# x in two column halves loaded by GpSimd, in odd tiles on 15 of 16 DMA engines: a field-pair projection on Trainium2

## Chip, cores and metric

The kernel runs on one core of one Trainium2 chip. The metric is the device time of one execution in microseconds (us); the time of a kernel is the median over its runs.

## The reference

The input `r_x` holds 2048 rows of 32 fields with 64 numbers each (fp32). For each of the 496 pairs of fields (i, j), i < j, field i is multiplied by that pair's own 64x64 matrix, and the result is multiplied element by element with field j:

```python
PAIRS = np.array(list(combinations(range(32), 2)), dtype=np.int32)
xi = x[:, PAIRS[:, 0], :]
xj = x[:, PAIRS[:, 1], :]
proj = jnp.einsum('bpd,pod->bpo', xi, W)      # W: 496 x 64 x 64
return proj * xj                              # 2048 x 496 x 64
```

The output has 2048 x 31744 numbers (260 MB); x has 2048 x 2048 (16.8 MB), and W some 8 MB.

## The kernel before, in words

**Tiles.** The 2048 rows are done in 16 tiles of 128 rows (`P`), a row to a partition. W stays in SBUF (`w_sb`) after the start. x of a tile stands in `x_sb[tile % 2]`, 128 rows of 2048 numbers (8 KB), one DMA for the whole tile. It is needed twice: turned (fields on the partitions) as the matmuls' weights, in `x_t`, and as it is, for the product with field j.

**A tile on TensorE (PE).** A tile has 21 steps (0 to 20, from `plan`). In each, `project` fills two halves of PSUM, `proj[b][0]` and `proj[b][1]`; b alternates. After step 9 (`TURN_BEFORE = 10`) stands the item "turn": PE waits until x of the *next* tile is there and turns it with 16 transposes (`turn`, L272); ScalarE (ACT) copies the result into `x_t` (L236).

**Out of PSUM.** VectorE (DVE) multiplies `proj[b][0]` with field j into the staging buffer (L338). For two steps of three (`pool_steps`) ACT copies `proj[b][1]` into the staging buffer (L260), and GpSimd (POOL) multiplies it there with field j (L221); the other halves are DVE's.

**Staging and stores.** There are four staging buffers (`staged[0]` to `staged[3]`, "slots", from `MERGED`): steps 0 to 3, 4 to 7, 8 to 13, 14 to 20. SyncE (SP) sends each to `out` with one DMA of 128 rows per tile (L191; in the first and the last tile in 11 smaller ones). A slot is written again only once its last store has landed (`slot_free`): DVE and ACT wait for that. The stores of slots 0 to 3 have 30208, 26112, 31488 and 39168 bytes in a row.

**The x load.** `load_x` stands in ACT's program ahead of item 3 (`LOAD_BEFORE`) of each tile from 1 to 14: after ACT's copies of steps 0 and 1 it loads x of the next tile (L245) into the buffer that the tile before has done with. In a tile, then, ACT issues the load at item 3 and PE needs it at item "turn" after step 9. The first two tiles of x are loaded by SP at the start (L195, L197, L205). All engines but PE have their programs written out for all 16 tiles; PE loops over pairs of tiles.

Of the kernel before, what the change touches and what calls it, by code (L numbers as in the profile page):

```python
# [9 lines left out]
P = 128  # L10
# [3 lines left out]
LOAD_BEFORE = 3  # L14
# [1 line left out]

MERGED = [[0, 1], [2, 3], [4, 5, 6], [7, 8, 9, 10]]

DMA_SCRATCH = 1024

def pair_index(i, j, fields):
# [49 lines left out]

def field_pair_project(nc, x, w, ident, out, fields, dim):
    batch = x.shape[0]
    tiles = batch // P
    steps, groups = plan(fields, dim)
    w_at, w_ends = w_columns(fields, dim)
# [9 lines left out]
    def items(tile):  # L88

        for n, item in enumerate(last_tile if tile.last else whole_tile):
            yield item, (1 + n) % 2, tile.number * per_tile + (1 + n) // 2

    pool_steps = [s for s in range(len(steps) - 1) if s % 3 != 2]
    group_of = {s: g for g, group in enumerate(groups) for s in group}

    def group_range(g):
        segments = [seg for s in groups[g] for unit in steps[s] for seg in unit]
        first = min(pair_index(i, j, fields) for i, j, _ in segments)  # L100
        assert sum(n for _, _, n in segments) == max(
            pair_index(i, j, fields) + n for i, j, n in segments) - first
        return first, sum(n for _, _, n in segments)
# [16 lines left out]
    def every_tile(emit):  # L120

        for t in range(tiles):
            emit(Tile(t, t % 2, t // 2, last=t == tiles - 1))

    def each_tile(eng, emit):

        emit(Tile(0, 0, 0))
        with eng.Fori(0, (tiles - 2) // 2) as t:
            emit(Tile(2 * t + 1, 1, t))
            emit(Tile(2 * t + 2, 0, t + 1))  # L130
        emit(Tile(tiles - 1, 1, tiles // 2 - 1, last=True))

    with ExitStack() as ctx:  # L133
        def sb(name, shape, dt=F32):
            return ctx.enter_context(nc.sbuf_tensor(name, shape, dt))

        def sem(name):
            return ctx.enter_context(nc.semaphore(name))
# [3 lines left out]
        x_sb = [sb(f"x_sb{h}", [P, fields * dim]) for h in range(2)]  # L142
# [7 lines left out]

        ident_loaded = sem("ident_loaded")
        x_first_loaded = [sem(f"x_first_loaded{h}") for h in range(2)]
        x_loaded = [sem(f"x_loaded{h}") for h in range(2)]
        w_loaded = [sem(f"w_loaded{c}") for c in range(len(w_cuts) - 1)]
        filled = [[sem(f"filled{b}{h}") for h in range(2)] for b in range(2)]
        emptied = [[sem(f"emptied{b}{h}") for h in range(2)] for b in range(2)]

        pool_scaled = [sem(f"pool_scaled{g}") for g in range(len(groups))]
# [14 lines left out]
        @block.sync  # L173
        def _(sp):
            def emit(tile):
                where = {item: (b, use) for item, b, use in items(tile)}
                fine = tile.first or tile.last
                for these in [[g] for g in range(len(groups))] if fine else MERGED:
                    k, g = slot_of[these[0]], these[-1]
                    first, n = group_range(these[0])[0], sum(group_range(h)[1] for h in these)  # L180

                    pooled = [h for h in these if any(s in pool_steps for s in groups[h])]
                    if pooled and these[0] == 0:
                        sp.wait_ge(pool_scaled[pooled[-1]], tile.number + 1)
                    b, use = where[groups[g][-1]]
                    sp.wait_ge(emptied[b][groups[g][-1] not in pool_steps], use + 1)
                    if pooled and these[0] > 0:
                        sp.wait_ge(pool_scaled[pooled[-1]], tile.number + 1)
                    at = (first - slot_range[k][0]) * dim  # L190
                    sp.dma_start(out[bass.ds(tile.number * P, P), first * dim:(first + n) * dim],  # L191
                                 staged[k][:, at:at + n * dim]).then_inc(stored[k], 16)

            half = fields * dim // 2
            sp.dma_start(x_sb[0][:, 0:half], x[0:P, 0:half]).then_inc(x_first_loaded[0], 16)  # L195
            sp.dma_start(w_sb[:, w_cuts[0]:w_cuts[1]], w[:, w_cuts[0]:w_cuts[1]]).then_inc(w_loaded[0], 16)  # L196
            sp.dma_start(x_sb[0][:, half:], x[0:P, half:]).then_inc(x_first_loaded[1], 16)  # L197
            for c in range(1, len(w_cuts) - 2):
                sp.dma_start(w_sb[:, w_cuts[c]:w_cuts[c + 1]], w[:, w_cuts[c]:w_cuts[c + 1]]  # L199
                             ).then_inc(w_loaded[c], 16)  # L200

            c = len(w_cuts) - 2
            sp.dma_start(w_sb[0:dim, w_cuts[c]:w_cuts[c + 1]], w[0:dim, w_cuts[c]:w_cuts[c + 1]]  # L203
                         ).then_inc(w_loaded[c], 16)
            sp.dma_start(x_sb[1][:], x[P:2 * P, :]).then_inc(x_loaded[1], 16)  # L205

            every_tile(emit)
            for k in range(slots):
                sp.wait_ge(stored[k], 16 * (tiles - 2 + 2 * len(MERGED[k])))

        @block.gpsimd
        def _(pool):
            def emit(tile):
                for item, b, use in items(tile):
                    if item not in pool_steps:
                        continue
                    for i, j, n in steps[item][1]:
                        product = staged_part(item, i, j, n)

                        pool.wait_ge(emptied[b][1], use + 1)  # L220
                        last = nc.gpsimd.tensor_tensor(  # L221
                            product, product, x_sb[tile.parity][:, j * dim:(j + n) * dim], ALU.mult)
                    g = group_of[item]
                    if item == max(s for s in groups[g] if s in pool_steps):
                        last.then_inc(pool_scaled[g], 1)

            every_tile(emit)

        @block.scalar
        def _(act):  # L230
            act.dma_start(ident_sb[:], ident).then_inc(ident_loaded, 16)

            def turned_out(b, use, to):
                for h in range(2):
                    act.wait_ge(filled[b][h], use + 1)
                    nc.scalar.activation(x_t[to][:, h * (UNIT // P):(h + 1) * (UNIT // P), :].rearrange(  # L236
                        "p k b -> p (k b)"), proj[b][h][:], ACT.Copy).then_inc(emptied[b][h], 1)

            def load_x(tile):

                _, b, use = list(items(Tile(tile.number - 1, 1 - tile.parity, None)))[-1]

                act.wait_ge(emptied[b][1], use + 1)
                act.wait_ge(pool_scaled[group_of[pool_steps[-1]]], tile.number)
                act.dma_start(x_sb[1 - tile.parity][:], x[bass.ds((tile.number + 1) * P, P), :]  # L245
                              ).then_inc(x_loaded[1 - tile.parity], 16)

            def emit(tile):
                for item, b, use in items(tile):
                    if item == LOAD_BEFORE and not tile.first and not tile.last:  # L250
                        load_x(tile)
                    if item == "turn":
                        turned_out(b, use, 1 - tile.parity)
                    elif item in pool_steps:
                        (i, j, n), = steps[item][1]
                        k = slot_of[group_of[item]]
                        if item == min(s for s in pool_steps if slot_of[group_of[s]] == k):
                            slot_free(act, tile, k)
                        act.wait_ge(filled[b][1], use + 1)  # L259
                        nc.scalar.activation(staged_part(item, i, j, n), proj[b][1][:, 0:n * dim],  # L260
                                             ACT.Copy).then_inc(emptied[b][1], 1)

            turned_out(0, 0, 0)
            every_tile(emit)

        @block.tensor
        def _(pe):
# [31 lines left out]
            def emit(tile):  # L299
                for item, b, use in items(tile):  # L300
                    if item == "turn":
                        pe.wait_ge(x_loaded[1 - tile.parity], 16 * tile.half + 16)
                        for h in range(2):
                            pe.wait_ge(emptied[b][h], use)
                            turn(b, 1 - tile.parity, h)
                    else:
                        project(tile, item, b, use)
# [67 lines left out]
```

## Time and profile before

| | |
|---|---|
| median of 3 runs | 684.77 us (684.7 to 685.42) |
| the profiled execution's own time | 684.55 us |
| its span (first to last instruction) | 682.7 us |
| busy in the span | PE 573.4 us, DVE 409.3, POOL 391.9, ACT 208.4 |
| moved by DMA | 285.20 MB, 418 GB/s on the mean |
| PE's waits for x (L272) | 71.2 us in 14 tiles |

The profile's page gives busy times, the span in 40 slices, the DMA queues (q1 is SP's, q10 is ACT's), a chain of waits followed back from the end, and groups of instructions by line. The trace behind it answers for any stretch of time: busy time, granted clock of PE, share of the 16 DMA engines' time, rate.

### The profile page before, as it was taken

Reading aid. Unit: us, or ns where it says so; the run is one execution under the profiler, and the core shown is the slowest. Engines: PE = TensorE matmul, PEld = TensorE weight load, DVE = VectorE, ACT = ScalarE, POOL = GpSimd, SP = SyncE. Lnnn points to the kernel's source line nnn. Section 1 sums busy time; section 2 is a strip of 40 time slices with the busy share of each in tenths; the row PEclk is TensorE's granted clock in tenths of the full one; section 3 lists DMA queues with packets and bytes.
Section 4 is the critical chain, followed back from the end, with each engine's and each line's share of the span. In section 5 each row is a group of like instructions: output and inputs, shape, how many; then the busy total and the mean of one; then the engine's idle time right before and its main releaser. Section 6 shows DMA issues by size and latency. Waiting matters only on the chain.

```text
span 682.7 us, 7003 instructions
## 1 busy us (share of the span) xinstructions
PE 573.4 (84%) x2704; PEld 363.3 (53%) x2704; DVE 409.3 (60%) x528; ACT 208.4 (31%) x257; POOL 391.9 (57%) x228
## 2 busy tenths in 40 slices
PE   6899989979799796988969889697996979979930
PEld 4565646546465564645646456464654646546520
DVE  1677775837567473764837638386583756837730
ACT  3334333323233333332323323233332323332300
POOL 1768674646566374674646836468464665647720
PEclk9999999989899898998989989899898989989975
DMA  8999999999999999999999999999999999999995
GB/s 336 386 426 425 439 438 423 434 436 428 432 432 431 432 428 436 435 427 428 431 427 429 428 404 410 428 421 407 426 426 424 422 415 429 399 439 419 421 421 233
DMA packets 15648, 285.20 MB, mean 418 GB/s; under 512 B 1744, under 2 KB 1872, under 8 KB 3856
## 3 DMA queue, kind: packets, MB, share of 16 engines
q1 hardware_dynamic: 13472, 270.28, 93.3%
q10 hardware_dynamic: 2160, 14.75, 5.1%
q8 instruction: 5, 0.08, 0.0%
q14 instruction: 11, 0.09, 0.0%
HBM read 24.97 MB, written 260.05 MB: 417 GB/s over the span
## 4 chain that ended last, share of the span: by engine, by line
PE 55%; DMA 37%; DVE 2%; SPq 1%; issue 1%; ACT 0%; DVEq 0%; ACTq 0%
PE proj L294 47%; DMA x_sb<-x_dram 37%; PE proj L272 7%; DVE staged L338 2%; SPq L199 1%; ACT staged L260 0%; SPq L203 0%; SPq L197 0%; SPq L196 0%; SPq L195 0%; DVEq L133 0%; ACTq L259 0%
## 5 line engine op out<-in xcount | busy, mean ns | idle before, releaser
L338 DVE TENSOR_TENSOR staged<-proj,x_sb 128x1024 f32<-128x1024 f32 (+7 forms) x528 | 409.3, 826 | 246.5 <-PE proj L294 210.8
L221 POOL TENSOR_TENSOR staged<-staged,x_sb 128x1024 f32<-128x1024 f32 (+4 forms) x224 | 391.7, 1755 | 261.4 <-ACT staged L260 258.4
L294 PE MATMUL proj<-w_sb,x_t 64*128 64x512 f32 (+7 forms) x2432 | 518.7, 533 | 3.6 <-DVE staged L338 2.1
L294 PEld LDWEIGHTS proj<-w_sb,x_t 64*128 64x128 f32 x2432 | 313.1, 188 | 204.3 <-issue 121.6
L260 ACT ACTIVATE staged<-proj 128x1024 f32<-128x1024 f32 (+4 forms) x224 | 174.6, 787 | 356.5 <-PE proj L294 329.1
L272 PE MATMUL proj<-ident_sb,x_sb 128*128 128x128 f32 x256 | 52.6, 390 | 71.2 <-DMA x_sb<-x_dram 71.2
L272 PEld LDWEIGHTS proj<-ident_sb,x_sb 128*128 128x128 f32 x256 | 47.1, 208 | 80.3 <-DMA x_sb<-x_dram 79.8
L236 ACT ACTIVATE x_t<-proj 128x1024 f32<-128x1024 f32 x32 | 32.5, 1024 | 86.2 <-PE proj L272 86.1
L311 PE MATMUL proj<-ident_sb 128*128 128x128 f32 x16 | 3.4, 405 | 5.6 <-DMA ident_sb<-ident_dram 5.6
L311 PEld LDWEIGHTS proj<-ident_sb 128*128 128x128 f32 x16 | 3.2, 223 | 5.6 <-DMA ident_sb<-ident_dram 5.6
L236 ACT ACT_TABLE_LOAD x1 | 1.3, 1283 | 1.2 <-PEq L368 1.2
L368 POOL MEMSET const-float32-0.0<- 128x1 f32 x1 | 0.1, 99 | 0.2 <-issue 0.2
L368 POOL MEMSET const-bfloat16-1.0<- 128x1 bf16 x1 | 0.1, 102 | 0.0
L368 POOL MEMSET const-uint8-127<- 128x1 uint8 x1 | 0.1, 102 | 0.0
L368 POOL MEMSET const-float32-1.0<- 128x1 f32 x1 | 0.1, 99 | 0.0
## 6 DMA issues: line engine op xcount, KB each, us to landing
out_dram<-staged SPq DMA_DIRECT2D x14, 4896.0 KB, 26.0
out_dram<-staged SPq DMA_DIRECT2D x14, 3936.0 KB, 23.0
out_dram<-staged SPq DMA_DIRECT2D x14, 3776.0 KB, 27.7
out_dram<-staged SPq DMA_DIRECT2D x14, 3264.0 KB, 27.7
x_sb<-x_dram ACTq DMA_DIRECT2D x14, 1024.0 KB, 17.8
out_dram<-staged SPq DMA_DIRECT2D x2, 1952.0 KB, 16.8
out_dram<-staged SPq DMA_DIRECT2D x2, 1824.0 KB, 20.6
out_dram<-staged SPq DMA_DIRECT2D x2, 1728.0 KB, 21.8
```

Of the source, the lines that this page charges most:

```text
L199: sp.dma_start(w_sb[:, w_cuts[c]:w_cuts[c + 1]], w[:, w_cuts[c]:w_cuts[c + 1]]).then_inc(w_loaded[c], 16)
L221: last = nc.gpsimd.tensor_tensor(product, product, x_sb[tile.parity][:, j * dim:(j + n) * dim], ALU.mult)
L236: nc.scalar.activation(x_t[to][:, h * (UNIT // P):(h + 1) * (UNIT // P), :].rearrange("p k b -> p (k b)"), proj[b][h][:], ACT.Copy).then_i ...
L260: nc.scalar.activation(staged_part(item, i, j, n), proj[b][1][:, 0:n * dim], ACT.Copy).then_inc(emptied[b][1], 1)
L272: last = nc.tensor.transpose(proj[b][h][:, n * P:(n + 1) * P], x_sb[of][:, k * P:(k + 1) * P], ident_sb[:])
L294: last = nc.tensor.matmul(proj[b][h][:, at:at + width], x_t[tile.parity][half, i // 2, :], w_sb[half, col:col + width], start=True, stop=True)
L311: nc.tensor.transpose(proj[1][0][:, 0:P], ident_sb[:], ident_sb[:])
L338: last = nc.vector.tensor_tensor(staged_part(item, i, j, n), proj[b][h][:, at:at + n * dim], x_sb[tile.parity][:, j * dim:(j + n) * dim], ...
L368: nc = bacc.Bacc("TRN2", target_bir_lowering=False, num_devices=1, dynamic_dma_scratch_size=DMA_SCRATCH)
```

## The change

Four things are changed.

1. On the host x is laid out as two column halves, `x[2, 2048, 1024]`; each row of a half has 4 KB. All loads of x read both halves of a row as two pieces of 4 KB (`x_rows_of`, `halves`).
2. `load_x` moves from ACT to POOL, ahead of the same item 3. In even tiles POOL issues one DMA of 128 rows.
3. In odd tiles (1, 3, ..., 13) the load is split into three: 120 rows and 1 row issued by POOL, and 7 rows issued by ACT (`load_x_rest`); in tile 13 the split is 105, 12 and 11 rows. By the constants' names 120 (or 105) rows are to be spread over the 15 DMA engines other than engine 4 (`LEFT_OUT`).
4. The second tile's x, loaded by SP in one DMA before, is now 112 and 11 rows by SP and 5 rows by POOL at its program's start (`IN_STEP`). `DMA_SCRATCH` goes from 1024 to 2048 bytes. PE's wait at the turn follows the new semaphores.

```diff
-DMA_SCRATCH = 1024
+DMA_SCRATCH = 2048
+LEFT_OUT = 4
+IN_STEP = LEFT_OUT + 1
+X_ROWS = (120, 1, 7)
+X_LAST_ROWS = (105, 16 - LEFT_OUT, 7 + LEFT_OUT)
...
+    def x_rows(tile):
+        if not tile.parity:
+            return (P,), 0
+        of = X_LAST_ROWS if tile.number == tiles - 3 else X_ROWS
+        return of[:-1], of[-1]
...
-            sp.dma_start(x_sb[1][:], x[P:2 * P, :]).then_inc(x_loaded[1], 16)
+            for row, rows in ((0, P - 16), (P - 16, 16 - IN_STEP)):
+                sp.dma_start(halves(x_sb[1][row:row + rows, :]), x_rows_of(P + row, rows)
+                             ).then_inc(x_second_loaded, 16)
...
         def _(pool):
+            def load_x(tile):
+                _, b, use = list(items(Tile(tile.number - 1, 1 - tile.parity, None)))[-1]
+                pool.wait_ge(emptied[b][1], use + 1)
+                pool.wait_ge(pool_scaled[group_of[pool_steps[-1]]], tile.number)
+                row = 0
+                for rows in x_rows(tile)[0]:
+                    pool.dma_start(halves(x_sb[1 - tile.parity][row:row + rows, :]),
+                                   x_rows_of((tile.number + 1) * P + row, rows)
+                                   ).then_inc(x_loaded[1 - tile.parity], 16)
+                    row += rows
+            pool.dma_start(halves(x_sb[1][P - IN_STEP:, :]), x_rows_of(2 * P - IN_STEP, IN_STEP)).then_inc(x_in_step, 16)
...
-            def load_x(tile):
+            def load_x_rest(tile):
...
-                act.dma_start(x_sb[1 - tile.parity][:], x[bass.ds((tile.number + 1) * P, P), :]
-                              ).then_inc(x_loaded[1 - tile.parity], 16)
+                rows = x_rows(tile)[1]
+                act.dma_start(halves(x_sb[1 - tile.parity][P - rows:, :]),
+                              x_rows_of((tile.number + 2) * P - rows, rows)).then_inc(x_rest_loaded, 16)
...
-                        pe.wait_ge(x_loaded[1 - tile.parity], 16 * tile.half + 16)
+                        if tile.first:
+                            pe.wait_ge(x_second_loaded, 32)
+                            pe.wait_ge(x_in_step, 16)
+                        elif tile.parity:
+                            pe.wait_ge(x_loaded[0], 32 * tile.half + 32)
+                            pe.wait_ge(x_rest_loaded, 16 * tile.half + 16)
+                        else:
+                            pe.wait_ge(x_loaded[1], 16 * tile.half)
```

POOL before, the first steps of tiles 1 and 2 (x_sb1 is tile 1's x, x_sb0 that of tiles 0 and 2):

```order
L221 TENSOR_TENSOR staged0<-staged0,x_sb1 128x1024
L221 TENSOR_TENSOR staged0<-staged0,x_sb1 128x896
L221 TENSOR_TENSOR staged0<-staged0,x_sb1 128x768
L221 TENSOR_TENSOR staged1<-staged1,x_sb1 128x1024 x2
...
L221 TENSOR_TENSOR staged0<-staged0,x_sb0 128x1024
L221 TENSOR_TENSOR staged0<-staged0,x_sb0 128x896
L221 TENSOR_TENSOR staged0<-staged0,x_sb0 128x768
```

Nothing but products stands there. The same place on POOL after the change:

```order
L268 TENSOR_TENSOR staged0<-staged0,x_sb1 128x1024
L268 TENSOR_TENSOR staged0<-staged0,x_sb1 128x896
L251 DMA x_sb0<-x_dram 120x2x1024
L251 DMA x_sb0<-x_dram 1x2x1024
L268 TENSOR_TENSOR staged0<-staged0,x_sb1 128x768
L268 TENSOR_TENSOR staged1<-staged1,x_sb1 128x1024 x2
...
L268 TENSOR_TENSOR staged0<-staged0,x_sb0 128x1024
L268 TENSOR_TENSOR staged0<-staged0,x_sb0 128x896
L251 DMA x_sb1<-x_dram 128x2x1024
L268 TENSOR_TENSOR staged0<-staged0,x_sb0 128x768
```

The loads stand behind POOL's products of steps 0 and 1 (1024 and 896 wide) and ahead of that of step 3 (768 wide), whose end lets SP store slot 0. ACT before, the same places of tiles 1 and 2:

```order
L260 ACTIVATE staged<-proj 128x896
L245 DMA x_sb<-x_dram 128x2048
L260 ACTIVATE staged<-proj 128x768
...
L260 ACTIVATE staged<-proj 128x1024
L260 ACTIVATE staged<-proj 128x896
L245 DMA x_sb<-x_dram 128x2048
L260 ACTIVATE staged<-proj 128x768
```

ACT issues the whole load there, behind its own copy of step 1. After the change:

```order
L308 ACTIVATE staged<-proj 128x896
L293 DMA x_sb<-x_dram 7x2x1024
L308 ACTIVATE staged<-proj 128x768
...
L308 ACTIVATE staged<-proj 128x1024
L308 ACTIVATE staged<-proj 128x896
L308 ACTIVATE staged<-proj 128x768
```

In odd tiles 7 rows are left to ACT, and in even tiles nothing.

## Rows read from the trace of the kernel before

**Rows 1.** The page: DMA busy tenths and GB/s in 40 slices; totals.

```profile
DMA  8999999999999999999999999999999999999995
GB/s 336 386 426 425 439 438 423 434 436 428 432 432 431 432 428 436 435 427 428 431 427 429 428 404 410 428 421 407 426 426 424 422 415 429 399 439 419 421 421 233
DMA packets 15648, 285.20 MB, mean 418 GB/s; under 512 B 1744, under 2 KB 1872, under 8 KB 3856
```

**Rows 2.** The page: DMA queue, packets, MB, share of 16 engines' span.

```profile
q1 hardware_dynamic: 13472, 270.28, 93.3%
q10 hardware_dynamic: 2160, 14.75, 5.1%
```

**Rows 3.** Stretches: us, busy of PE, PEld, DVE, ACT, POOL, clock, DMA share, GB/s.

```profile
31.00:354.00 323.00, 284.62 (x1346) 179.38 (x1347) 204.10 (x264) 103.55 (x128) 196.66 (x113) 0.94 1.01 431
354.00:654.00 300.00, 266.95 (x1254) 169.51 (x1252) 190.52 (x246) 95.40 (x119) 181.58 (x105) 0.93 0.99 420
654.00:682.70 28.70, 0.00 (x0) 0.00 (x0) 1.80 (x7) 0.00 (x0) 0.00 (x0) 0.56 0.74 311
```

**Rows 4.** The same columns: the last microseconds of the span.

```profile
675.00:676.00 1.00, 0.00 (x0) 0.00 (x0) 0.00 (x0) 0.00 (x0) 0.00 (x0) 0.50 0.13 56
676.00:677.00 1.00, 0.00 (x0) 0.00 (x0) 0.00 (x0) 0.00 (x0) 0.00 (x0) 0.50 0.06 24
677.00:680.00 3.00, 0.00 (x0) 0.00 (x0) 0.00 (x0) 0.00 (x0) 0.00 (x0) 0.50 0.06 27
680.00:682.40 2.40, 0.00 (x0) 0.00 (x0) 0.00 (x0) 0.00 (x0) 0.00 (x0) 0.50 0.04 18
```

**Rows 5.** Chain of waits, one late tile: start, us, what.

```profile
502.45 17.87 DMA x_sb<-x_dram
...
520.37 3.67 PE proj L272 x16
524.04 2.49 PE proj L294 x9
...
527.64 9.19 PE proj L294 x36
...
536.94 6.65 PE proj L294 x30
...
543.67 17.54 DMA x_sb<-x_dram
```

**Rows 6.** Waits, longest first, 168 to 209 us: us in total, times, longest.

```profile
DVE staged L338 <- DMA out_dram<-staged: 5.3, 1, 5.3
ACT staged L260 <- DMA out_dram<-staged: 4.7, 1, 4.7
PE proj L272 <- DMA x_sb<-x_dram: 4.7, 1, 4.7
```

**Rows 7.** The same view, 503 to 544 us.

```profile
DVE staged L338 <- PE proj L294: 15.4, 11, 9.6
...
PE proj L272 <- DMA x_sb<-x_dram: 5.3, 1, 5.3
```

**Rows 8.** Timeline of that late tile: start, us, engine, line, operation [idle before].

```profile
496.46 18.56 PE L294 MATMUL proj<-w_sb,x_t 64*128 64x448 f32 x87
...
501.49 4.40 POOL L221 TENSOR_TENSOR staged<-staged,x_sb 128x1024 f32<-128x1024 f32 x2 [3.21 <-ACT staged L260]
...
502.45 0.33 ACTq L245 DMA_DIRECT2D x_sb<-x_dram  x1
...
520.37 3.67 PE L272 MATMUL proj<-ident_sb,x_sb 128*128 128x128 f32 x16 [5.35 <-DMA x_sb<-x_dram]
```

**Rows 9.** Line 245, the 14 x loads: us from issue to landing.

```profile
DMA to landing us min/median/max: 9.3/17.8/19.2
```

**Rows 10.** The page: store issues of slots 3, 2, 0, 1, median us to landing.

```profile
out_dram<-staged SPq DMA_DIRECT2D x14, 4896.0 KB, 26.0
out_dram<-staged SPq DMA_DIRECT2D x14, 3936.0 KB, 23.0
out_dram<-staged SPq DMA_DIRECT2D x14, 3776.0 KB, 27.7
out_dram<-staged SPq DMA_DIRECT2D x14, 3264.0 KB, 27.7
```

More of the change, by code:

```diff
@@ L74, in field_pair_project @@
 def field_pair_project(nc, x, w, ident, out, fields, dim):
-    batch = x.shape[0]
+    batch = x.shape[1]
     tiles = batch // P
@@ L123, in every_tile, with x_rows_of, halves @@
             emit(Tile(t, t % 2, t // 2, last=t == tiles - 1))
+    def x_rows_of(row, rows):
+        return x[:, row:row + rows, :].rearrange("h r c -> r h c")
+    def halves(rows):
+        return rows.rearrange("r (h c) -> r h c", h=2)
+    def x_rows(tile):
+        if not tile.parity:
+            return (P,), 0
+        of = X_LAST_ROWS if tile.number == tiles - 3 else X_ROWS
+        assert sum(of) == P
+        return of[:-1], of[-1]
     def each_tile(eng, emit):
@@ L152, in field_pair_project @@
         x_first_loaded = [sem(f"x_first_loaded{h}") for h in range(2)]
+        x_second_loaded = sem("x_second_loaded")
+        x_in_step = sem("x_in_step")
         x_loaded = [sem(f"x_loaded{h}") for h in range(2)]
+        x_rest_loaded = sem("x_rest_loaded")
         w_loaded = [sem(f"w_loaded{c}") for c in range(len(w_cuts) - 1)]
@@ L194, in _ @@
             half = fields * dim // 2
-            sp.dma_start(x_sb[0][:, 0:half], x[0:P, 0:half]).then_inc(x_first_loaded[0], 16)
+            sp.dma_start(x_sb[0][:, 0:half], x[0, 0:P, :]).then_inc(x_first_loaded[0], 16)
             sp.dma_start(w_sb[:, w_cuts[0]:w_cuts[1]], w[:, w_cuts[0]:w_cuts[1]]).then_inc(w_loaded[0], 16)
-            sp.dma_start(x_sb[0][:, half:], x[0:P, half:]).then_inc(x_first_loaded[1], 16)
+            sp.dma_start(x_sb[0][:, half:], x[1, 0:P, :]).then_inc(x_first_loaded[1], 16)
             for c in range(1, len(w_cuts) - 2):
@@ L212, in _ @@
         def _(pool):
+            def load_x(tile):
[9 more added lines that the diff above has]
+            pool.dma_start(halves(x_sb[1][P - IN_STEP:, :]), x_rows_of(2 * P - IN_STEP, IN_STEP)).then_inc(x_in_step, 16)
             def emit(tile):
                 for item, b, use in items(tile):
+                    if item == LOAD_BEFORE and not tile.first and not tile.last:
+                        load_x(tile)
                     if item not in pool_steps:
@@ L244, in load_x @@
                 act.wait_ge(pool_scaled[group_of[pool_steps[-1]]], tile.number)
-                act.dma_start(x_sb[1 - tile.parity][:], x[bass.ds((tile.number + 1) * P, P), :]
-                              ).then_inc(x_loaded[1 - tile.parity], 16)
+                rows = x_rows(tile)[1]
+                act.dma_start(halves(x_sb[1 - tile.parity][P - rows:, :]),
+                              x_rows_of((tile.number + 2) * P - rows, rows)).then_inc(x_rest_loaded, 16)
             def emit(tile):
                 for item, b, use in items(tile):
-                    if item == LOAD_BEFORE and not tile.first and not tile.last:
-                        load_x(tile)
+                    if item == LOAD_BEFORE and not tile.first and not tile.last and x_rows(tile)[1]:
+                        load_x_rest(tile)
                     if item == "turn":
@@ L363 @@
     arrays = {
-        "x_dram": np.ascontiguousarray(r_x).reshape(batch, fields * dim),
+        "x_dram": np.ascontiguousarray(
+            np.asarray(r_x).reshape(batch, 2, fields * dim // 2).transpose(1, 0, 2)),
         "w_dram": w,
```

## Prediction

> **What bounds the kernel now.** I read the DMA lines first, since no compute engine is full: PE, the busiest, has 284.6 us of work in the 323 us of the early tiles. The 16 DMA engines are full. From 31 to 354 us their share is 1.01 (records overlap a little) at 431 GB/s; from 354 to 654 us it is 0.99 at 420 GB/s [rows 1, 3]. So early tiles run at the DMA engines' rate, late ones 11 GB/s under it, and the last 28.7 us fall to 311 GB/s. Three losses against 431 GB/s can be written down: the late tiles, 300 x (1 - 420/431) = 7.7 us; the tail, 28.7 x (1 - 311/431) = 8.0 us; and the start, which the change hardly touches.
>
> What makes the tail? Its last rows: 56 GB/s from 675 to 676 us, then 24 to 27 GB/s at a share of 0.06, which is one engine of 16 [rows 4]. One DMA engine works alone for the last 5.6 us or so, while the second ended near 676. 
>
> What makes the late tiles slow? Two things could, and they are of nearly equal size. The first is a loop through x. The chain of a late tile goes from the issue of the x load (17.87 us to its landing) over the 16 transposes to PE's steps without a gap, to the next issue: 41.2 us from 502.45 to 543.67 [rows 5]. PE stood ready at 515.0 and waited 5.3 us for x, and no engine waited for a store; in an early tile DVE and ACT waited 5.3 and 4.7 us for a store to land, so there the DMA engines set the pace [rows 6 to 8]. The second is the lagging engine: a slot is free only when its slowest engine is through. Which of the two rules the late tiles no row separates; to get the 7.7 us back, both must go.
>
> Why does x take 17.87 us? Its 8 rows on each engine need 2.5 us by themselves: q10's 5.1% of 16 x 682.7 us over 14 x 128 rows of 8 KB is 0.311 us a row [rows 2]. The rest is taking turns: stores are always queued (they land 23 to 28 us after issue [rows 10], where one needs 8 to 12 us alone), q1 moves 26.5 KB per us and engine, so a store row of 31.7 KB on the mean takes 1.20 us, and 8 turns of 1.20 + 0.31 are 12.1 us. Some 5.8 us are left for start and end. That the shortest load took 9.3 us [rows 9] fits a shorter queue.
>
> **The change, part by part.**
>
> *The lagging engine's relief.* If engine 4 is the lagging one and the split does what its names say, it carries 2 rows of x instead of 8 in seven loads and 9 instead of 8 in the second tile's: 41 rows less, 41 x 0.311 = 12.8 us. What it lags is about 5.6 us at the end plus at most the 7.7 us that the others lost in the late tiles: 13.3 us. The sizes match, so it would end with the others. The engines that take the seven ACT rows get 7 rows more in the whole run, 2.2 us; by the mean over 16 engines nothing is added.
>
> *The load issued by POOL.* POOL is in order, and the load stands behind its products of steps 0 and 1. In the late tile these end at 501.49 + 4.40 = 505.89 us, against ACT's issue at 502.45: 3.4 us later [rows 8]. For PE not to wait, x must land by 515.0, 9.1 us after that; for the loop to be no longer than now, 17.87 - 3.44 = 14.4 us after. The trace holds no load issued by POOL. Its bounds: if an engine passes its 16 pieces of 4 KB in one go, 5.8 + 2.5 = 8.3 us and PE waits for nothing, or at worst for a microsecond or two more of issue; if it gives a store row its turn after each piece, 5.8 + 16 x (1.20 + 0.155) = 27.5 us. I take the first: the loads now leave one 8 KB row per turn because q10 holds one row per packet [rows 2], and a queue filled by POOL need not. This is the part of the prediction with the least under it.
>
> The Trainium skill (DMA: Bandwidth & Descriptors, "Queues, rings and completion order") says that an engine drains a whole packet, typically 9 to 17 descriptors, before it turns to another queue; 8 rows x 2 halves and a completion are 17, which is the first bound. The same page ("SWDGE vs HWDGE vs iDMA") says that a packet which GpSimd builds is preferably at most 4096 B, which is the second bound and speaks against this change. The trace agrees with neither, since no run here has such a queue.
>
> *What POOL and SP pay.* POOL gains 21 DMA instructions and one at the start. ACT's issue takes 0.33 us [rows 8]; a POOL issue may take that or a few times as much. It delays the product of step 3 and with it slot 0's store by 0.3 to some 5 us; that store waits some 18 us in the queue (27.7 us to landing, 9.1 us of its own) [rows 10], so I cost it at nothing; above 10 us it would show. POOL has 196.7 us of work in 323 [rows 3]. ACT loses 14 issues, keeps 7 of small loads, none of which it waits for. The second tile's load in three pieces costs SP one more issue, and the 5 rows go early beside the first loads: 0 to 0.5 us.
>
> *Two pieces of 4 KB for a row of 8 KB.* Rows of 8 KB and of 20 KB on the mean move at the same 26.5 KB per us (14.75 MB in 5.1%, 270.28 in 93.3% [rows 2]), so size costs nothing down to 8 KB; for 4 KB I allow 0 to 2 us in the run, and take 1.
>
> *What is late next.* With x there, PE runs ahead (it works 9 us of 10 [rows 3]) until a slot is taken; then the waits of the early tiles return, and the DMA engines set the pace at 431 GB/s.
>
> **The sum**, against the profiled execution: span 682.7; late tiles back to 431 GB/s, -7.7; tail without the lone engine, -5.6 + 0.3 (its last 0.14 MB shared by all) = -5.3; 4 KB pieces +1; the engines with 7 rows more, and the second engine of the tail, which may now be last, +2; start +0.3. That is 673.0. The profiled execution's time is 684.55, 1.85 over its span, and the median 0.2 over that: 673.0 + 2.05 = 675. If nothing of the +3.3 comes true and the tail closes wholly (-8.0 for -5.3) it is 669; if only half of the late loss comes back, 679.
>
> **The rivals.**
>
> *The relief misses.* The lagging engine is not the one that is left out, or the rows fall otherwise. For it: no view names an engine. Against it: the size of the relief, 12.8 us, is just the lag. Then x comes early, but late tiles run at the lagging engine's pace and the lone tail stays; it may even carry 7 to 14 rows more: 684.8 + 0 to 2 + 0 to 4.4, so 685 to 691, and I take 686.5. The Trainium skill (DMA: Bandwidth & Descriptors, "Why a DMA increments its semaphore by 16 and not by 1") has a way to this: some copies issued by GpSimd run on 16 engines with rows/16 rounded up for each, so 120 rows would leave out the last engine and not a chosen one. No run here shows such a copy.
>
> *x takes turns at 4 KB.* The POOL load lands after 27.5 us. The loop is then 3.4 + 9.6 = 13 us longer in 14 tiles: up to 867; while x is late the stores run dry and x gets through sooner, so some 840 us. It decides from 14.4 us on between POOL's issue and the landing. For it: on q1 and q10 each row is a packet of its own [rows 2]. Against it: nothing but that POOL's queue is another one.
>
> *Only the tail moves.* The relief works, but POOL's later issue eats what the burst wins (3.4 us of issue and some 6 us more before the first piece): the loop stays at 41.2 us, and 684.8 - 5.3 leaves 679.5.
>
> **How the numbers follow.** Forecast 0.67 (669 to 679), only the tail 0.07 (679.5), relief misses 0.14 (685 to 691, half of it within 0.2% of 684.8), turns at 4 KB 0.12 (near 840). About 0.2%, 1.4 us, is what can be told from no change. Faster: 0.67 + 0.07 = 0.74; same: 0.07; slower: 0.07 + 0.12 = 0.19. A range from 669 to 688 holds 0.62 of the forecast's 0.67, the 0.07 and most of the 0.14: about 0.8.
>
> **What would show it.** Right: the chain of waits no longer shows x as its largest part in late tiles, PE's waits for x (71.2 us) fall below 20 us, DVE's and ACT's waits for stores appear in every tile; the rate stays near 431 GB/s to the end of the tiles; no stretch of several us at a share of 0.06 at the end. Wrong: POOL's loads take over 14 us to land (turns at 4 KB); or they land early, but the late rate is 420 and the lone engine stays (relief misses); or the loop is still 41 us with the tail closed.

## The result and the profile after

The kernel after takes 837.99 us (median of 4 runs, 836.61 to 839.07) against 684.74 us before (684.14 to 685.42) on the same chip: 1.224 times as long (95% interval 1.2222 to 1.2259). The profiled execution has a span of 836.1 us. The forecast was 675 us; what came is the rival "x takes turns at 4 KB", which was priced at some 840 us.

The page of after: the DMA lines, the three queues that carry data, the largest shares of the chain of waits, the transposes (PE, L320) with PE's idle time ahead of them, POOL's issues (L251), and the landing times of the loads and of the stores of slots 3, 2, 0 and 1:

```profile
DMA  9999995967959669497595985959859499494998
GB/s 357 376 426 436 415 402 229 418 265 313 412 224 422 285 283 416 202 421 334 253 422 225 413 343 238 411 227 418 362 221 402 205 440 388 193 430 205 429 407 376
...
q1 hardware_dynamic: 13601, 270.24, 76.7%
q0 software_dynamic: 4064, 14.29, 4.2%
q10 hardware_dynamic: 303, 0.50, 0.2%
...
DMA 44%; PE 40%; POOL 7%; DVE 2%; ACT 2%; issue 2%; SPq 1%; ACTq 0%; DVEq 0%
...
L320 PE MATMUL proj<-ident_sb,x_sb 128*128 128x128 f32 x256 | 56.7, 413 | 227.1 <-DMA x_sb<-x_dram 227.1
...
L251 POOL DMA_DIRECT2D x_sb<-x_dram x21 | 14.8, 708 | 0.0
...
out_dram<-staged SPq DMA_DIRECT2D x14, 4896.0 KB, 14.0
out_dram<-staged SPq DMA_DIRECT2D x14, 3936.0 KB, 10.8
out_dram<-staged SPq DMA_DIRECT2D x14, 3776.0 KB, 16.1
out_dram<-staged SPq DMA_DIRECT2D x14, 3264.0 KB, 17.4
x_sb<-x_dram POOLq DMA_DIRECT2D x7, 1024.0 KB, 24.4
x_sb<-x_dram POOLq DMA_DIRECT2D x6, 960.0 KB, 24.9
```

Where [rows 1] were a row of nines, every tile now has a slice or two at 4 to 7 tenths. The load lands 24.4 us after POOL's issue, where ACT's took 17.8 [rows 9]. PE waits 227.1 us for x, where it waited 71.2. And the stores land in 10.8 to 17.4 us, where they took 23.0 to 27.7 [rows 10]: their queue runs dry. Of the 4064 packets on POOL's queue q0, 3488 are pieces of 4 KB (14.29 MB) and the rest small ones; before, q10 had one packet for a row of 8 KB [rows 2].

One late tile in the chain of waits (start, us, what), to be read against [rows 5]:

```profile
525.49 24.37 DMA x_sb<-x_dram
...
549.90 3.67 PE proj L320 x16
553.58 2.80 PE proj L342 x11
...
557.48 9.19 PE proj L342 x36
...
566.78 4.59 PE proj L342 x22
...
572.55 1.88 POOL staged L268
...
574.87 2.09 POOL staged L268
576.96 0.75 POOL x_sb L251
577.70 26.23 DMA x_sb<-x_dram
```

The turn of the loop is 577.70 - 525.49 = 52.2 us; before it was 41.2. Some 11.0 us more in 14 tiles would be 154 us, as much as the whole loss (153). Two parts make them: the load itself, 24.37 for 17.87 (+6.5), and the copies, POOL's products and its issue that now stand between PE's step and the next load (the rest, 4.5).

The same tile in stretches (us, busy of PE, PEld, DVE, ACT, POOL, clock, DMA share, GB/s): while x is loading, after it has landed, and until the next issue:

```profile
525.49:549.90 24.41, 9.19 (x41) 5.08 (x39) 8.42 (x10) 3.83 (x5) 10.61 (x7) 0.74 1.01 424
549.90:566.00 16.10, 15.84 (x76) 11.09 (x77) 8.88 (x11) 5.77 (x8) 7.03 (x5) 0.87 0.34 146
566.00:577.70 11.70, 11.70 (x57) 7.05 (x56) 9.16 (x15) 3.74 (x5) 8.36 (x6) 1.00 1.01 430
```

While x loads, the DMA engines are full with x and the stores that are still queued. When x has landed they soon have nothing left: 146 GB/s at a share of 0.34 for 16 us, until PE has made new products.

### The profile page after: what moved, and what is told of

It is laid out like the page before. It is cut to its first block, busy times and chain, and to the rows that moved or that the text cites. A ratio compares the mean times of both kernels' runs of the same rounds, so it can differ in the third digit from the quotient of the medians.

```text
span 836.1 us, 7033 instructions
## 1 busy us (share of the span) xinstructions
PE 576.8 (69%) x2704; PEld 367.1 (44%) x2704; DVE 410.3 (49%) x528; ACT 208.4 (25%) x257; POOL 406.5 (49%) x250
## 3 DMA queue, kind: packets, MB, share of 16 engines
q0 software_dynamic: 4064, 14.29, 4.2%
## 4 chain that ended last, share of the span: by engine, by line
DMA 44%; PE 40%; POOL 7%; DVE 2%; ACT 2%; issue 2%; SPq 1%; ACTq 0%; DVEq 0%
DMA x_sb<-x_dram 44%; PE proj L342 33%; POOL staged L268 7%; PE proj L320 7%; DVE staged L394 2%; ACT staged L308 2%; POOL x_sb L251 1%; SPq L227 1%; SPq L234 0%; SPq L231 0%; SPq L225 0%; SPq L224 0%; SPq L223 0%; ACTq L307 0%; DVEq L156 0%
## 5 line engine op out<-in xcount | busy, mean ns | idle before, releaser
L320 PE MATMUL proj<-ident_sb,x_sb 128*128 128x128 f32 x256 | 56.7, 413 | 227.1 <-DMA x_sb<-x_dram 227.1
L320 PEld LDWEIGHTS proj<-ident_sb,x_sb 128*128 128x128 f32 x256 | 50.9, 221 | 236.1 <-issue 119.6
L251 POOL DMA_DIRECT2D x_sb<-x_dram x21 | 14.8, 708 | 0.0
L256 POOL DMA_DIRECT2D x_sb<-x_dram x1 | 0.7, 738 | 0.9 <-POOLq L425 0.9
## 6 DMA issues: line engine op xcount, KB each, us to landing
out_dram<-staged SPq DMA_DIRECT2D x14, 3936.0 KB, 10.8
out_dram<-staged SPq DMA_DIRECT2D x14, 3264.0 KB, 17.4
x_sb<-x_dram POOLq DMA_DIRECT2D x7, 1024.0 KB, 24.4
```

The costliest lines, as they stand in the source:

```text
L251: pool.dma_start(halves(x_sb[1 - tile.parity][row:row + rows, :]), x_rows_of((tile.number + 1) * P + row, rows)).then_inc(x_loaded[1 - til ...
L256: pool.dma_start(halves(x_sb[1][P - IN_STEP:, :]), x_rows_of(2 * P - IN_STEP, IN_STEP)).then_inc(x_in_step, 16)
L320: last = nc.tensor.transpose(proj[b][h][:, n * P:(n + 1) * P], x_sb[of][:, k * P:(k + 1) * P], ident_sb[:])
```

## The experiments

Theory A: each piece of x, whoever filled its queue, waits for one store row on its DMA engine; the time to landing is the number of pieces on an engine times (store row + piece), and some 6 us. Theory B: the cost is POOL's (later issue, slower queue, busy engine), and the size of the pieces matters little. The lagging engine is a third question.

**The two halves of the change apart.** e1: before, with x in column halves, still loaded by ACT. e2: before, with the load issued by POOL, rows of 8 KB, no split. e3: both, without the split of odd tiles. Each was run once; before, on the same chip, took 684.2 us (median of 7).

```diff
 e1
-act.dma_start(x_sb[1 - tile.parity][:], x[bass.ds((tile.number + 1) * P, P), :]
+act.dma_start(x_sb[1 - tile.parity][:].rearrange("r (h c) -> r h c", h=2),
+              x[:, bass.ds((tile.number + 1) * P, P), :].rearrange("h r c -> r h c")
 e2: load_x moved from ACT to POOL, ahead of the same item 3
-act.dma_start(x_sb[1 - tile.parity][:], x[bass.ds((tile.number + 1) * P, P), :]
+pool.dma_start(x_sb[1 - tile.parity][:], x[bass.ds((tile.number + 1) * P, P), :]
```

> The kernel before with x in two column halves alone: ACT still issues one load of 128 rows, now as 256 pieces of 4 KB. Theory A (each piece of x waits for one store row, whoever issues the load): 3.7 us to the first piece and 16 turns of 1.20 + 0.16 = 21.7 us, 25 us to landing instead of 17.9; the loop of a tile grows by some 7 us, 780 to 800 us in all. Theory B (a load issued by GpSimd is slow in itself, by its place behind POOL's products and its longer start): landing stays near 18 us and the time near 685 us.

> POOL issues the load, at the changed kernel's place, but x keeps its layout: one DMA of 128 rows of 8 KB in every tile, no split. Theory A, if POOL's queue keeps a row as one piece: 6 us to the first piece and 8 turns of 1.20 + 0.31, 18 us to landing, plus 3 us of later issue: loop 45 us, 730 to 745 us. If the queue cuts rows at 4 KB: as the changed kernel, 838 us. Theory B: as the changed kernel, about 838 us, with 8 KB packets.

> The changed kernel without its split: POOL issues one DMA of 128 rows in two halves in every tile, SP loads the second tile in one. Theory A: the split costs nothing, 24 to 26 us to landing and 838 us. Theory C (the three pieces of the odd tiles, on 15 engines and on one, are what is slow): clearly under 838 us, half way to 685.

| kernel | issued by | pieces | us | us to landing |
|---|---|---|---|---|
| before | ACT | 8 of 8 KB | 684.2 | 17.8 |
| e1 | ACT | 16 of 4 KB | 772.8 | 25.0 |
| e2 | POOL | 8 of 8 KB | 722.5 | 17.6 |
| e3 | POOL | 16 of 4 KB | 816.1 | 24.4 |
| after | POOL, split | 16 of 4 KB | 838.0 | 24.4 to 26.1 |

The page of e1: the queue of the x loads, and their landing:

```profile
q10 hardware_dynamic: 3952, 14.75, 4.7%
...
x_sb<-x_dram ACTq DMA_DIRECT2D x14, 1024.0 KB, 25.0
```

The same lines of e2:

```profile
q0 software_dynamic: 2016, 14.68, 4.8%
...
x_sb<-x_dram POOLq DMA_DIRECT2D x14, 1024.0 KB, 17.6
```

The same lines of e3:

```profile
q0 software_dynamic: 3808, 14.68, 4.4%
...
x_sb<-x_dram POOLq DMA_DIRECT2D x14, 1024.0 KB, 24.4
```

The landing follows the pieces and not the issuer: 17.6 and 17.8 us with 8, 24.4 and 25.0 with 16. So theory A holds for the load. The trace's records of single packets show the turns themselves: of the 3488 pieces of after, 2969 are followed on their engine by a row of a store (the packet that starts as the piece ends) and 135 by another piece; for the others the record is not clear. In e1, with ACT's queue, it is 3010 of 3584 and 127. Theory B holds for a part of the time: e2 has the landing of before and is 38 us slower, 2.7 us a tile, because POOL issues later. The halves alone cost 89 us, POOL alone 38, both together 132, nearly the sum. The split of odd tiles costs the last 22 us; theory A had expected e3 to be as slow as after, and that was a miss. In after the 1 row that POOL issues last lands 26.1 us after its issue, 1.7 us more than the even tiles' loads, and the two issues take 1.33 us for 0.78: 2.3 us in each of seven odd tiles, some 16 of the 22.

**Shorter store rows.** If x waits for a store row at each turn, half the row gives back half the wait. e4 is before with every slot's store of tiles 1 to 14 as two DMAs, each of half the columns (13 to 20 KB rows). e5 is after with each of these stores in four. e6 is e3 with each in four.

```diff
-sp.dma_start(out[bass.ds(tile.number * P, P), first * dim:(first + n) * dim],
-             staged[k][:, at:at + n * dim]).then_inc(stored[k], 16)
+cuts = [n * dim * p // parts for p in range(parts + 1)]
+for p0, p1 in zip(cuts, cuts[1:]):
+    sp.dma_start(out[bass.ds(tile.number * P, P), first * dim + p0:first * dim + p1],
+                 staged[k][:, at + p0:at + p1]).then_inc(stored[k], 16)
```

> The kernel before, with each store of tiles 1 to 14 issued as two DMAs of half a row each (15.9 KB on the mean instead of 31.7). Theory A: a turn of x now costs 0.60 + 0.31 us, so x lands 13 us after its issue instead of 17.9 and PE hardly waits for it. If the loop through x ruled the late tiles of the kernel before, they go back to 431 GB/s: 677 us. If the lagging DMA engine ruled them: unchanged, 684 us, with PE's wait for x gone. If turns are not by pieces: landing still 18 us, 685 us.

> The changed kernel with each store of tiles 1 to 14 issued as four DMAs of a quarter row (7.9 KB on the mean). Theory A: 16 turns of 0.30 + 0.16 and 6 us to the first piece, so x lands some 13 to 14 us after POOL's issue instead of 24 to 26, the loop falls to some 40 us and the 150 us are gone: under 700 us. With the relief of the lagging engine real (Theory R): 12.8 us less than the same kernel without the split (e6), about 680 us, and no engine alone at the end. Without it: as e6, about 692 us.

> As e5, without the split: POOL loads all 128 rows in one DMA in every tile (4 KB pieces), stores in quarter rows. No engine is relieved: x lands in 13 to 14 us, the lagging engine sets the pace and ends alone for 10 us or more, as in e4; some 690 to 695 us.

e4 took 688.86 us (ratio 1.0069, 1.0052 to 1.0086), e5 704.10 (1.0282, 1.0265 to 1.0299), e6 701.39 (1.0247). The page of e4, landing of x:

```profile
x_sb<-x_dram ACTq DMA_DIRECT2D x14, 1024.0 KB, 13.1
```

The page of e5, the same:

```profile
x_sb<-x_dram POOLq DMA_DIRECT2D x7, 1024.0 KB, 13.8
x_sb<-x_dram POOLq DMA_DIRECT2D x6, 960.0 KB, 13.1
```

Theory A again: with half rows 5.8 + 8 x (0.60 + 0.31) = 13.1 us was worked out and 13.1 measured. Quarter rows take 134 of the 153 us off after, and nothing in the x load was changed: with the packets' order above, this shows that the turns were the cause.

As whole times the three missed: e4 lies 4 us over the highest of its three cases, e5 12 us over its 692, and e6 6 us over the top of its range. e5 is 2.7 us slower than e6, where a relief that worked would have made it 12.8 us faster. And none of these is faster than before. The stretches of e4 show why (columns as above; early tiles, late tiles, the end):

```profile
31.00:354.00 323.00, 291.20 (x1358) 181.40 (x1357) 204.20 (x264) 105.27 (x130) 196.98 (x113) 0.96 1.01 428
354.00:654.00 300.00, 264.00 (x1218) 165.91 (x1216) 187.55 (x243) 92.50 (x116) 178.37 (x103) 0.95 1.01 427
...
676.00:686.00 10.00, 0.00 (x0) 0.00 (x0) 0.00 (x0) 0.00 (x0) 0.00 (x0) 0.50 0.06 25
```

And e4's waits (us in total, times, longest):

```profile
DVE staged L342 <- DMA out_dram<-staged: 105.9, 29, 6.2
...
ACT staged L264 <- DMA out_dram<-staged: 83.2, 20, 5.7
```

PE waits for x in one tile only, 1.2 us; DVE and ACT wait for stores 29 and 20 times. The late tiles run at 427 GB/s instead of 420 [rows 3], and the gain comes back at the end: one engine works alone for over 10 us, at 25 GB/s and a share of 0.06, where it was 5.6 [rows 4]. The lagging engine sets the end in e4, and taking the loop through x away won nothing.

The packets' records of before show what lags. Of the 128 rows of a store of slot 0 some 8, one behind the other as on one engine, take 1.16 us for the 1.12 of nearly all others; in slot 1 it is 1.00 for 0.97. That is some 3% of a row, and from tile 7 on 6 or more of them are among the store's last 8 rows to end. When that engine is alone at the end, its rows of 9728 bytes take 0.37 us as the others' did.

**Which engine lags.** Five kernels are e4 with ACT's load of x cut by rows, so that some engines get one row of 8 KB more and others one less.

```diff
-act.dma_start(x_sb[1 - tile.parity][:], x[bass.ds((tile.number + 1) * P, P), :]
+row = 0
+for rows in X_SPLIT[tile.parity]:       # f1: (128,), (120, 8); f2: (112, 12, 4); f3: (112, 10, 6)
+    act.dma_start(x_sb[1 - tile.parity][row:row + rows, :],      # f4: (112, 14, 2); g1: (112, 11, 5)
+                  x[bass.ds((tile.number + 1) * P + row, rows), :]
```

> e4 (stores in half rows, x by ACT in 8 KB rows: 688.9 us, ended by one DMA engine alone), but in odd tiles ACT loads x as 120 rows and 8 rows. 
> e4 with x loaded by ACT as 112, 12 and 4 rows in every tile: engines 0 to 3 carry 9 rows a tile, 4 to 11 carry 8, 12 to 15 carry 7. A row is 0.31 us, 14 loads 4.3 us. By Theory L the time says where the lagging engine is: 693 us for 0 to 3, 689 for 4 to 11 (engine 4 among them), 684.5 for 12 to 15.

> e4 with x loaded by ACT as 112, 10 and 6 rows in every tile: engines 0 to 5 carry 9 rows, 6 to 9 carry 8, 10 to 15 carry 7. 693 us if the lagging engine is one of 0 to 5 (engine 4 among them), 689 for 6 to 9, 684.5 for 10 to 15.

> e4 with x loaded by ACT as 112, 14 and 2 rows in every tile: engines 0 and 1 carry 9 rows, 2 to 13 carry 8, 14 and 15 carry 7. 693 us if the lagging engine is 0 or 1, 689 for 2 to 13 (engine 4 among them), 684.5 for 14 and 15.

> e4 with x loaded by ACT as 112, 11 and 5 rows in every tile: engines 0 to 4 carry 9 rows, 5 to 10 carry 8, 11 to 15 carry 7. f1 to f4 leave engines 4 and 5 for the one that lags: 693 to 694 us if it is 4, 689 to 690 if it is 5.

| kernel | engines with a row more | us | over e4 |
|---|---|---|---|
| f1 (7 loads) | 0 to 7 | 691.71 | 2.9 |
| f2 (14 loads) | 0 to 3 | 690.13 | 1.3 |
| f3 (14 loads) | 0 to 5 | 693.63 | 4.8 |
| f4 (14 loads) | 0 and 1 | 689.67 | 0.8 |
| g1 (14 loads) | 0 to 4 | 694.06 | 5.2 |

The second column is by the Trainium skill (DMA: Bandwidth & Descriptors, "Why a DMA increments its semaphore by 16 and not by 1"): a DMA issued by SP or ACT runs on the largest number of engines up to 16 that divides its rows, and on the lowest-numbered ones. No run here shows an engine's number. By that counting f1, f3 and g1 hold the lagging engine and f2 doesn't, which leaves engine 4 alone. (e4, f1 to f4 and g1 ran on three chips, on which before differs by 0.3 us.) The sizes agree: a row of 8 KB takes 0.31 us, 14 of them 4.3, on top of the 0.8 to 1.3 us that the cut itself costs. So the end moves with the rows of that one engine, a row for a row, upward at least.

**The relief with POOL's loads.** e8 and g2 are e5 with 11 and with 5 in the place of 4. e12 goes back to rows of 8 KB, with odd tiles as 105, 9 and 8 rows by POOL and 6 by ACT and stores in halves; g4 is e12 with POOL's load ahead of item 0, and g3 is g4 with 5 for 4.

```diff
-LEFT_OUT = 4
+LEFT_OUT = 5         # g2, g3; 11 in e8
-X_ROWS = (120, 1, 7)
+X_ROWS = (105, 9, 8, 6)          # e12, g3, g4, with rows of 8 KB
-if item == LOAD_BEFORE and not tile.first and not tile.last:
+if item == 0 and not tile.first and not tile.last:          # g3, g4, on POOL
```

> As e5, with the number of the engine left out set to 11 instead of 4. Theory R (engine 4 lags, and the split leaves out the engine that it names): engine 11 is relieved for nothing, and engine 4 carries one or two rows more per odd tile: as e6 or 2 to 4 us over it, 692 to 697 us. If the relief doesn't depend on which engine is named: as e5.

> e5 (the changed kernel with stores in quarter rows, 704.1 us, one engine alone for the last 14 us) with the number of the engine left out set to 5 instead of 4. If engine 5 lags and the split leaves out the engine it names: 12.8 us of it are gone and the 2.2 us that ACT's rows add, so about 690 us, and the lone tail is nearly gone. If engine 4 lags: as e8, 704 to 706 us, with the tail.

> x in whole rows of 8 KB again, issued by POOL; in odd tiles 105, 9 and 8 rows by POOL and 6 by ACT, so that engine 4 has 3 rows of x instead of 8; stores in half rows as in e4. Theory A: 8 turns of 0.60 + 0.31 and 6 us, 13 us to landing. Theory R: engine 4 is relieved of 7 x 5 x 0.31 = 11 us against e4's 688.9: 676 to 680 us. If a load of whole rows is spread otherwise than one in two halves: as e4, 688 us or over.

> e12 (697.6 us, bound by the loop through x: 42.5 us a tile) with POOL's load moved ahead of its product of step 0, some 3 us earlier, so that the loop is 39 to 40 us and the DMA engines set the pace; engine 5 is the one left out. If engine 5 lags and whole rows are spread as named: 677 to 681 us, faster than the kernel before; if not, 688 to 691 us with one engine alone at the end.

> As g3 with engine 4 left out. If engine 4 lags: 677 to 681 us. If engine 5 lags: 688 to 691 us, with one engine alone at the end.

e8 took 705.61 us, g2 704.08, e12 697.56, g3 696.92 and g4 696.93. The end of e5 (columns as above):

```profile
690.00:702.00 12.00, 0.00 (x0) 0.00 (x0) 0.00 (x0) 0.00 (x0) 0.00 (x0) 0.50 0.06 27
```

The end of e6, which has no split:

```profile
686.00:698.00 12.00, 0.00 (x0) 0.00 (x0) 0.00 (x0) 0.00 (x0) 0.00 (x0) 0.50 0.06 26
```

The end of g3:

```profile
686.00:690.00 4.00, 0.00 (x0) 0.00 (x0) 0.00 (x0) 0.00 (x0) 0.00 (x0) 0.50 0.06 25
```

One engine works alone for 12 us and more, with the split (e5) as without it (e6), and whether 4, 5 or 11 is named. The packets' records show the lag as it grows. In e6 the last of the 512 quarter rows of slot 0's store ends 1.5 us after the 33rd last in tile 1 (an engine has 32 of them), and 11.5 us after it in tile 9; in e5 it is 10.2 us in tile 9, in g2 10.6, in e8 11.7. Four split loads that relieve the lagging engine of 6 rows each would have taken 7.4 us off. So the split misses the engine that lags in nearly all loads. e12 has no lone tail, and the likely reason is another: there PE waits 84.5 us for x again, the DMA engines have gaps (0.98 and 408 GB/s in the late tiles), and the lagging engine can catch up in them. g4, which has the same split and names the same engine, has no such waits (1.8 us for x) and ends with an engine alone as g3 does. g3 and g4 are 6 us over the higher of the two times expected, and no run shows why. Which number would hit the lagging engine is open: POOL's queue need not count engines as ACT's does, and only three of 16 numbers were tried.

**The relief without POOL.** h1 and h2 are before with a few stores cut into 112 rows and four times 4 rows, so that, by the same counting, every engine but the lowest four has a row less: three stores of the last tile (h1), or the store of slot 1 in tiles 5 and 10 and one of the last tile (h2).

```diff
+CUT = (112, 4, 4, 4, 4)
+CUT_STORES = ((15, 5), (15, 6), (15, 7))       # h2: ((5, 2), (10, 2), (15, 6))
-sp.dma_start(out[bass.ds(tile.number * P, P), first * dim:(first + n) * dim],
-             staged[k][:, at:at + n * dim]).then_inc(stored[k], 16)
+for rows in CUT if (tile.number, these[0]) in CUT_STORES else (P,):
+    sp.dma_start(out[bass.ds(tile.number * P + row, rows), first * dim:(first + n) * dim],
+                 staged[k][row:row + rows, at:at + n * dim]).then_inc(stored[k], 16)
+    row += rows
```

> The kernel before, but three stores of the last tile (rows of 10496, 9472 and 8448 bytes) go out as 112 rows and four times 4 rows: the 16 rows that are left over of 128 then fall on a few engines, and every other engine has one row less of each, 28.4 KB. The trace of before has 319 ns for a row of 8448 bytes and 356 ns for one of 9472, so 1.07 us less for the lagging engine, if it is not among those few, and 3.2 us more for those few. Theory 'one lagging engine sets the end': 684.4 - 1.07, so some 683.3 us, with a shorter lone tail (4.5 us for 5.6). Rival 'the loop through x sets the end': no change, 684.4. If the lagging engine is one of the few, 687.6.

> The kernel before, with the same cut (112 rows and four times 4) in the store of slot 1 in tiles 5 and 10 (rows of 26112 bytes, 0.985 us each in the trace of before) and in one store of the last tile (9472 bytes): 2.33 us less for the lagging engine, 7.0 us more for the few engines that take the rows. Theory 'one lagging engine sets the pace of the late tiles and the end': 682.1 us if the few engines have that much slack (5.6 us of the tail and some 1 us of each late tile). Rival 'the loop through x sets the late tiles': only the cut in the last tile counts, 684.0, or above 684.4 where the few engines make a slot wait.

h1 took 694.43 us (688.32 to 696.96 in six runs; 1.0133, 1.0102 to 1.0164), over everything that was expected. h2 took 703.14 to 715.96 us in six runs (by the four lower ones 1.0309, 1.0284 to 1.0333), far above the 684.4 from which its rival counted. The stretch behind h2's first cut store (columns as above):

```profile
239.00:262.00 23.00, 18.14 (x87) 10.59 (x83) 12.49 (x17) 4.86 (x6) 12.02 (x7) 0.98 1.01 307
```

The same microseconds of before:

```profile
239.00:262.00 23.00, 23.00 (x113) 14.08 (x110) 17.13 (x22) 7.51 (x9) 16.65 (x9) 1.00 1.02 435
```

The engines are as busy (1.01 for 1.02) and move 307 GB/s for 435: rows take longer. So the cut has a price of its own that hides what it relieves, and these two runs don't settle the relief.

## Why the prediction was wrong

**The step that failed** is the choice in "The load issued by POOL". It had two ends, 8.3 us if an engine passes its 16 pieces in one go, and 27.5 us if a store row has its turn after each, and it took the first. The runs show the second: 24.4 us to landing. Followed packet by packet in the trace of after, the first piece of the load issued at 525.49 starts 6.0 us later. From there pieces and the stores' packets alternate on an engine: 16 pieces of 0.16 us, and between them one row of 39168 bytes (1.59 us), 8 rows of 30208 (1.12 each), 4 of 26112 (0.97 each) and twice a completion packet of 4 bytes (0.01), which takes a turn as a row does. That is 17.0 us, and the landing comes 1.4 us after the last piece. The formula of the second end was right in kind (5.8 + 16 x 1.355 = 27.5). Its 16 turns of the mean row were too many and too long, since 13 rows averaging 1.1 us came between the pieces, and its 5.8 us for start and end was too little: on POOL's queue it is 6.0 + 1.4 = 7.4. The nearest row spoke for this end: [rows 2, 9] had the 8 rows of ACT's load in 17.8 us, one packet a row, and nothing spoke for another habit of POOL's queue but that it was another queue. e2 shows that it has none.

The rule that stood beside the first end, a whole packet of 9 to 17 descriptors before the engine turns to another queue (the Trainium skill, DMA: Bandwidth & Descriptors, "Queues, rings and completion order"), isn't what any run here shows: a turn is one row or one piece, for ACT's queue (e1) as for POOL's (e3). Nor is 4096 B the largest piece of a turn on POOL's queue: e2's rows of 8 KB pass whole, 2016 packets for 14.68 MB, and land in 17.6 us.

**POOL's later issue** was right: 3.4 us were read from POOL's products in [rows 8]. In after both queues issue in one tile, at the same place of the program. The timeline (start, us, engine, line, operation):

```profile
572.55 4.41 POOL L268 TENSOR_TENSOR staged<-staged,x_sb 128x1024 f32<-128x1024 f32 x2 [3.20 <-ACT staged L308]
...
573.51 0.28 ACTq L293 DMA_DIRECT2D x_sb<-x_dram  x1
...
576.90 1.33 POOL L251 DMA_DIRECT2D x_sb<-x_dram  x2
```

576.90 - 573.51 = 3.4 us. What was wrong is that the burst would pay for it. e2 has its price alone, 38 us or 2.7 us a tile.

**What POOL pays** was in its range: 0.71 us an issue (14.8 us for 21), forecast 0.3 to 5 us of delay. That it costs nothing didn't hold: with x late, POOL stands in the chain, and the second issue of odd tiles is part of the split's 22 us.

**Two pieces of 4 KB** were costed at 0 to 2 us, by their share of the engines' time, which is right (q0's 4.2% of 836 us is 35 us for 14.3 MB; before it was 5.1% of 683, also 35, for 14.7). But a piece also costs a turn, and that was 89 us (e1). This is the same mistake in a second place: the number of pieces had to be multiplied by the turn, not their bytes by the rate.

**What bounds the kernel before** was right: two limits of nearly equal size. With x early (e4) the late tile's turn is still 41.2 us (526.96 - 485.77), set by stores, and the end goes to the lagging engine. The chain of e4 (start, us, what):

```profile
485.77 28.28 DMA out_dram<-staged
...
526.96 28.40 DMA out_dram<-staged
```

**The relief** (-12.8 us) was priced right for a row (0.31 us, f3 and g1), and engine 4 lags if ACT's counting is taken. But with POOL's split loads the lone tail stayed wherever x was not late in every tile (e5, e8, g2 to g4), so the rival "the relief misses" holds as well; in after it doesn't show, since the engines stand idle for a part of each tile.

**The rival "turns at 4 KB"** was worked out at 840 us and deciding from 14.4 us to landing; 838.0 us at 24.4 us came. Its mechanism was right and its chance, 0.12, too small. That the times meet so closely is in part luck: 840 was an estimate below 867, and of the 838.0 the turns and POOL's later issue make 816.1 (e3); the split's 22 us stood in no sum.

## What to carry to other kernels

A small load that shares the DMA engines with a queue of long rows costs its number of pieces on an engine times a turn, and a turn is one piece and one row of the other queue: count the pieces before the bytes. Here it made no difference who issued it; making the other queue's rows shorter did (17.8 to 13.1 us with half rows), at the price of some rate (431 to 428 GB/s in the early tiles). Before a load is moved to another engine, read in the timeline what stands ahead of it there: here 3.4 us of products, in each tile, on the path.

## What the runs showed of the hardware

- A queue filled by POOL and one filled by ACT take turns with the stores alike, piece by piece, for 4 KB and for 8 KB (e1 to e3); a completion packet of 4 bytes takes a turn too (after, e1). The first piece starts later: 6.0 us after POOL's issue in after, 3.7 us after ACT's in before.
- Cutting a store by rows can slow all stores around it: 307 GB/s at a share of 1.01 in h2, and single rows of 26112 bytes there took up to 5.5 us for 0.97. The Trainium skill (SBUF — State Buffer, "Door 1: The DMA port swizzle") gives each group of 8 partitions a DMA port of its own. Engines that take rows in another order would then meet at one port; that would fit, but no run here tells it from another cause. ACT's x loads, cut the same way (f1 to g1), showed no such slowing: 0.8 to 1.3 us in all where the lagging engine had no row more.
- One DMA engine of 16 is slower than the others while all work (1.16 us for 1.12 in a row of 30208 bytes, in before), and sets the end by itself: 5.6 us alone in before, over 10 in e4 and 12 and more in e5 and e6.
